# GpSimd sums tile 13, and tiles 12 and 13 are scattered with accumulation

**Profiler page.** The page is one execution under the profiler, slowest core; times in us unless marked ns, Lnnn a source line. Parts: engine busy times, 40 slices in busy tenths (PEclk is TensorE's granted clock), DMA queues, the critical chain, the costliest instruction groups (busy, mean ns, idle before and its releaser), DMA issues.

```text
span 160.9 us, 2988 instructions
## 1 busy us (share of the span) xinstructions
PE 145.5 (90%) x795; PEld 76.2 (47%) x804; DVE 121.7 (76%) x260; ACT 102.4 (64%) x205; POOL 112.7 (70%) x140
## 2 busy tenths in 40 slices
PE   6896789999997999999999999999999999999900
PEld 2484445555552555444444444444444444466400
DVE  4736789879586757798888988988768777799930
ACT  6958849598784698769778787654544545534400
POOL 6342677787839634359999999959559598888640
PEclk9999999999999999999999999999999999999995
DMA  4897649675794697446997977977754744815040
GB/s 173 312 311 197 251 93 351 174 219 145 225 367 133 187 202 267 96 82 91 123 124 139 135 107 128 143 110 135 102 79 75 109 76 58 127 10 126 2 164 32
DMA packets 32303, 24.05 MB, mean 150 GB/s; under 512 B 24736, under 2 KB 24736, under 8 KB 32288
## 3 DMA queue, kind: packets, MB, share of 16 engines
q1 hardware_dynamic: 28816, 15.47, 38.3%
q0 software_dynamic: 3328, 8.39, 27.5%
q10 hardware_dynamic: 144, 0.01, 0.1%
HBM read 9.71 MB, written 8.39 MB: 112 GB/s over the span
## 4 chain that ended last, share of the span: by engine, by line
PE 68%; DVE 17%; issue 4%; POOL 3%; ACT 3%; DVEq 1%; POOLq 0%; ACTq 0%
PE ps_ya L727 9%; PE ps_h L702 9%; PE ps_h L704 9%; PE ps_ya L732 9%; PE ps_h L703 9%; PE ps_ya L728 9%; PE ps_ya L774 7%; DVE wt L956 4%; PE ps_q L761 2%; PE ps_x L621 2%; POOL out_dram L400 2%; DVE ffn_max L1149 1%; DVE sil L1107 1%; ACT wt L473 1%; DVE a_t L1120 1%
## 5 line engine op out<-in xcount | busy, mean ns | idle before, releaser
L702 PE MATMUL ps_h<-wt,x_t 128*128 (+1 forms) x76 | 28.8, 379 | 0.5 <-DVE x_t L977 0.5
L703 PE MATMUL ps_h<-wt,x_t 128*128 (+1 forms) x76 | 28.8, 379 | 0.0
L704 PE MATMUL ps_h<-wt,x_t 128*128 (+1 forms) x76 | 28.8, 379 | 0.0
L727 PE MATMUL ps_ya<-wt,a_t 128*128 (+1 forms) x72 | 27.3, 379 | 1.2 <-DVE a_t L1120 1.1
L728 PE MATMUL ps_ya<-wt,a_t 128*128 (+1 forms) x72 | 27.3, 379 | 0.0
L396 POOL DMA_INDIRECT out_dram<-ctx_sb,row_of x12 | 22.0, 1830 | 2.3 <-issue 2.3
L1064 DVE SCALAR_TENSOR_TENSOR xg<-ps_ya,y_coef,xg 128x512 f32 (+1 forms) x18 | 13.5, 750 | 11.5 <-PE ps_ya L732 9.8
L335 POOL DMA_INDIRECT xg<-in_x_dram,row_of x16 | 16.1, 1004 | 6.2 <-issue 3.8
L732 PE MATMUL ps_ya<-wt,a_t 128*128 (+1 forms) x72 | 18.6, 379 | 0.0
L534 ACT ACTIVATE ctx_sb<-xg,mv 128x512 f32<-128x512 f32 x16 | 11.5, 721 | 11.1 <-DVE mv L1080 9.3
L344 POOL TENSOR_TENSOR rs<-ve,half 128x1 f32<-128x1 f32 x16 | 12.0, 751 | 9.2 <-DVE ve L967 5.0
(11 more groups left out here) (177 smaller groups left out, 305.1 us busy)
## 6 DMA issues: line engine op xcount, KB each, us to landing
out_dram<-bias_row SPq DMA_DIRECT2D x4, 1024.0 KB, 5.8
ctx_sb<-in_ctx_dram SPq DMA_DIRECT2D x3, 1024.0 KB, 8.4
ctx_sb<-in_ctx_dram SPq DMA_DIRECT2D x2, 512.0 KB, 3.9
ffn_sb<-in_L_ffn_weight_dram SPq DMA_DIRECT2D x1, 1024.0 KB, 6.2
a_t<-a_nat SPq DMA_TRANSPOSE x24, 3.4
xg<-in_x_dram,row_of POOLq DMA_INDIRECT x16, 3.7
bias_in<-in_L_ffn_bias_dram SPq DMA_DIRECT2D x1, 256.0 KB, 6.4
out_dram<-ctx_sb,row_of POOLq DMA_INDIRECT x16, 5.5
```

What stands on the lines that cost most here:

```text
L702: pe.matmul(to, x_hi, hi, start=(k == 0), stop=False)
L703: pe.matmul(to, x_lo, hi, start=False, stop=False)
L704: mm = pe.matmul(to, x_hi, lo, start=False, stop=(k == K - 1))
L727: pe.matmul(ps_y, a_hi, w_at(e0, 0, k, 0, D), start=(k == 0), stop=False)
```

**Timings so far.**

- time, median of 3: 162.84 us (162.77 to 163.19)
- time of the profiled execution: 162.82 us, its span 160.9 us
- TensorE busy: 145.5 us (90%)
- VectorE busy: 121.7 us (76%)
- GpSimd busy: 112.7 us (70%)
- ScalarE busy: 102.4 us (64%)
- share of the chain that ended last: PE 68%, DVE 17%

**Reference program.**

```python
x = x + tanh(g_xattn) * swiglu_of_own_expert(layernorm(x))     # 4 experts, chosen by token id
h = layernorm(x)
x_scale = max(abs(h)) / 127;  x_q = round(h / x_scale)         # int8 levels, for each token
acc = x_q @ w_q.T                                              # int8 by int8
x = x + tanh(g_ffn) * (acc * x_scale * w_scale + bias)
```

**Patch.** For tile 13 GpSimd forms the sum, in the tail, where VectorE did. Tiles 12 and 13 are scattered with accumulation onto the bias that `out` holds; for these two `x1b` is no longer formed, and VectorE sums tile 12 from `xg`. Tiles 14 and 15 are summed and scattered as before. The bias addition of tile 15 stands behind the scatter of tile 13 in GpSimd's order.

```diff
+        SUMMED_BY_DVE = [T - 4, T - 2, T - 1]
+
+        BIASED = range(T - 2, T)
...
+        def wait_summed(eng, i):
+            if i in SUMMED_BY_DVE:
+                eng.wait_ge(o_dve, SUMMED_BY_DVE.index(i) + 1)
+            elif i >= 0:
+                eng.wait_ge(R["o"], i + 1 - len([n for n in SUMMED_BY_DVE if n < i]))
...
             def biased(i):
                 gp.wait_ge(R["x1"], i + E + (i == L))
-                after(gp, o_dve, i - 2 - BY_DVE_LAST)
                 gp.tensor_tensor(x1b[i % 3], xg[:, i, :], bias_row[:, :], ALU.add).then_inc(R["x1b"], 1)
...
-                if i < BY_DVE_LAST:
-                    gp.wait_ge(R["o"], i + 1)
+                wait_summed(gp, i)
+                if i not in BIASED:
                     gp.indirect_dma_start(out_rows, rows, o_[i % 4], None, bounds_check=N - 1,
                                           compute_op=ALU.add).then_inc(scattered[i % 4], 16)
                 else:
-                    gp.wait_ge(o_dve, i - BY_DVE_LAST + 1)
                     gp.indirect_dma_start(out_rows, rows, o_[i % 4], None, bounds_check=N - 1,
                                           oob_is_err=False).then_inc(scattered[i % 4], 16)
...
             for s in range(J):
-                if BY_DVE_LAST <= s - 5 < T:
-                    biased(s - 5)
...
             biased(L - 1)
             x1_rstd(L - 1)
             rounded(L - 1)
+            summed(L - 2)
+            x1_rstd(L)
+            scatter(L - 2)
             biased(L)
-            x1_rstd(L)
-            for i in range(L - 2, T):
-                scatter(i)
+            scatter(L - 1)
+            scatter(L)
...
             def second_scaled(i):
                 dve.wait_ge(R["xs"], i + 1)
-                if i - 2 < BY_DVE_LAST:
-                    after(dve, R["o"], i - 1)
-                else:
-                    dve.wait_ge(o_dve, i - 1 - BY_DVE_LAST)
+                wait_summed(dve, i - 2)
...
             def summed(i):
                 dve.wait_ge(R["yt"], i + 1 + (i == L))
-                dve.wait_ge(R["x1b"], i - BY_DVE_LAST + 1)
+                x1 = xg[:, i, :]
+                if i in BIASED:
+                    dve.wait_ge(R["x1b"], i - BIASED[0] + 1)
+                    x1 = x1b[i % 3]
                 dve.wait_ge(scattered[i % 4], 16 * (i // 4))
-                dve.tensor_tensor(o_[i % 4], yt[i % 2], x1b[i % 3], ALU.add).then_inc(o_dve, 1)
+                dve.tensor_tensor(o_[i % 4], yt[i % 2], x1, ALU.add).then_inc(o_dve, 1)
...
             last_rounded()
-            summed(L - 2)
             second_scaled(L - 1)
             summed(L - 1)
             second_scaled(L)
```

**Estimate beforehand.** TensorE bounds the loop up to 143.5 us, then GpSimd's queue the tail: VectorE gains at most 0.1 us, the last scatter starts 0.5 to 0.8 us later, so 162.84 becomes about 163.5 us; range 163.0 to 164.0.

**After the run.** Change in run time: +1.0%.

| | before | after |
|---|---|---|
| time, median of 6 | 162.89 us (162.62 to 163.26) | 164.49 us (164.18 to 164.93) |
| ratio, 95% interval | | 1.0101 (1.0077 to 1.0125) |
| time of the profiled execution, its span | 162.82, 160.9 us | 164.19, 162.1 us |
| VectorE busy | 121.7 us | 122.5 us |
| GpSimd busy | 112.7 us | 113.0 us |

The kernel became 1.0% slower: 1.60 us by the medians. VectorE has one addition less to do, and is busy 0.8 us longer.

A forecast was written before the change was run, and what follows sets the result against it.

The forecast's parts named there:

- the loop would gain nothing from two bias additions fewer: Loop, up to 143.5 us: TensorE sets the pace, GpSimd waits for ScalarE, so the two lost additions are worth nothing.
- VectorE's missing sum: VectorE's tail: one addition of 0.68 us fewer, but tile 14's scaling needs TensorE's product; at most 0.1 us gained.
- the rounding of tile 14 would slip by 0.16 us: GpSimd's tail: tile 12's accumulating scatter adds 0.86 us, eats 0.70 us of waiting; rounding slips to 148.15 us.
- GpSimd's queue would set the end: GpSimd's tail fills up; the last scatter, also behind tile 14's scatter, starts 0.5 to 0.8 us later.
- the one on VectorE: VectorE's last sum waits for tile 15's bias addition, ending at 153.93 us; it ends about 154.67 instead of 154.18.

The follow-up runs named there:

- tile 12's part alone: Against the kernel before: only tile 12 is scattered with accumulation and loses its bias addition; tail order as before. 162.71 us, ratio 0.9979.

**Why the prediction was wrong.**

The main cause of the measured 1.6 us is one instruction of VectorE. Its sum of tile 14 took 2.39 us in place of 0.69, because GpSimd's bias addition of tile 15 had been moved beside it (151.45 to 153.25 us in the trace, the sum from 151.43 to 153.82). Less its own 0.69 us, the sum got to its data at about 153.13 us, an estimate, when that addition was nearly over. With the bias addition left out, and GpSimd's other work as in the change, the sum took 0.69 us and the kernel 1.0002 times the time of before (0.9981 to 1.0024). With a memset of the same tile in its place, which reads nothing, the sum took 0.69 us too and the kernel 0.9996 times (0.9976 to 1.0017). With the bias addition one place earlier, ahead of the accumulating scatter of tile 13, the sum took 0.76 us beside that scatter.

Before the change the same bias addition stood beside VectorE's reduction, which reads one tile, and neither was longer for it. Rows of the trace of before, GpSimd's first and VectorE's reduction last; the first three show tile 12's plain scatter and what followed it, for a point below:

```profile
144.42 1.03 POOL L400 DMA_INDIRECT out_dram<-ctx_sb,row_of  x1 [0.30 <-issue]
145.46 1.30 POOL L373 TENSOR_TENSOR ctx_sb<-xg,bias_row 128x512 f32<-128x512 f32 x1
146.69 0.59 POOL L383 TENSOR_TENSOR rs<-ve,half 128x1 f32<-128x1 f32 x1
...
148.64 1.27 POOL L373 TENSOR_TENSOR ctx_sb<-xg,bias_row 128x512 f32<-128x512 f32 x1
148.78 0.69 DVE L1087 TENSOR_REDUCE amax<-ctx_sb 128x1 f32<-128x512 f32 x1 [0.17 <-ACT ctx_sb L534]
```

Of the change's moves, then, the one that cost was this: GpSimd's sum of tile 13 and the scatter of tile 13, now with accumulation, were put ahead of the bias addition, so the addition met the sum of tile 14, which reads two tiles.

The Trainium skill, "SBUF — State Buffer", section "Who interferes with whom", has a rule for it: a VectorE instruction with two SBUF inputs contends with a GpSimd instruction that reads SBUF, not with one that only writes it, and whoever comes second waits until the other is done. The memset run and the run without the addition agree with it (0.69 us both times), and in the change's own trace the sum did wait until the addition was nearly done (2.39 us). Which of the two came first there can't be told from the rows: they put the start of the sum 0.02 us ahead of that of the addition, and a GpSimd row that stands behind a scatter begins before the scatter's row ends (151.45 against 151.95 us). That the two engines share a way of reading is the Trainium skill's account; the runs here show which pairs of instructions stall, and not the wires.

Point by point:

- That the loop would gain nothing from two bias additions fewer held: where the first of them had stood, GpSimd's idle time ahead of its next instruction grew from 0.45 to 1.76 us, and with the bias addition of tile 15 left out as well the kernel was no faster than before (1.0002). That VectorE's missing sum would bring at most 0.1 us held too: the scaling of tile 14 began 1.18 us behind the start of its product before (149.88 to 151.06 us) and 1.17 us after (149.47 to 150.64 us).
- That the rounding of tile 14 would slip by 0.16 us, because an accumulating scatter takes 1.83 us and not 0.97, failed. The 1.83 us was the mean of the loop's scatters; that of tile 12 took 1.55 us in the changed kernel (144.03 us), and the plain one 1.03 us before. From the scatter's start to the end of the power behind it there were 3.38 us after and 2.86 us before: 0.52 us more, where 0.86 was reckoned. The idle time ahead of the rounding took it up and shrank from 0.70 to 0.16 us. With tile 12's part alone the time was 0.9979 of before (0.9944 to 1.0014).
- That GpSimd's queue would set the end, with the last scatter 0.5 to 0.8 us later, did not hold in the changed kernel: there GpSimd waited 1.38 us for VectorE ahead of the scatter of tile 14. The queue itself was reckoned well: from the end of the power for tile 15 to the end of the bias addition 3.28 us were forecast and 3.19 us measured (150.06 to 153.25 us), though its terms were off: the issue ahead of the scatter took 0.30 us and not 0.19, the scatter 1.59 us and not 1.83. And it is a limit behind the first one: once the bias addition no longer met the sum, with scatter and bias addition swapped, the last scatter came 0.40 us later than before and the kernel took 163.54 us, 1.0047 times before (1.0025 to 1.0069).
- The step that failed is the one on VectorE: "VectorE's last sum, which began at 153.49 and took 0.69, waits for that addition". It carried every VectorE instruction over at its old length and let the two engines meet only at a semaphore. The bias addition had been over for 1.38 us (153.25 to 154.63) when the last sum began; what held that sum up was the sum of tile 14 in front of it, which took 1.70 us longer. The forecast was 0.66 us of loss, and 1.60 was measured. The direction was right, but in part by luck: the loss came by a stall that the forecast did not have, and not by the queue that it named.

The warning stood in the trace of before. In the loop VectorE's subtraction of two SBUF tiles (L1116) took 693 ns at its shortest and 969 ns at its longest. It and GpSimd's rounding (L378) at two places of that trace:

```profile
65.22 0.69 POOL L378 TENSOR_SCALAR ctx_sb<-ctx_sb,rtot 128x512 f32<-128x512 f32 x1 [0.62 <-DVE rtot L1096]
...
66.58 0.69 DVE L1116 TENSOR_TENSOR a_nat<-sil,a_nat 128x512 f16<-128x512 f32 x1
...
78.91 0.68 POOL L378 TENSOR_SCALAR ctx_sb<-ctx_sb,rtot 128x512 f32<-128x512 f32 x1
79.16 0.97 DVE L1116 TENSOR_TENSOR a_nat<-sil,a_nat 128x512 f16<-128x512 f32 x1
```

At 66.58 us the rounding was over (65.91) and the subtraction took 0.69 us. At 79.16 us the rounding ran until 79.59, and the subtraction took 0.97 us: it ended 0.54 us after the rounding did, as the long sum in the tail ended 153.82 - 153.25 = 0.57 us after the bias addition. All twelve subtractions follow this: 0.95 to 0.97 us where 0.42 to 0.43 us of the rounding were left, 0.80 to 0.84 us where 0.26 to 0.29 us were left, 0.69 us where none was. At 79.16 us VectorE started 0.25 us behind GpSimd, and it was VectorE that waited. It works the other way round too:

```profile
68.31 0.77 POOL L353 TENSOR_SCALAR xn<-xg,nm,rs 128x512 f32<-128x512 f32 x1
...
82.12 0.66 DVE L980 TENSOR_TENSOR x_nat<-xn,x_nat 128x512 f16<-128x512 f32 x1
82.33 1.09 POOL L353 TENSOR_SCALAR xn<-xg,nm,rs 128x512 f32<-128x512 f32 x1
```

Here VectorE came first, by 0.21 us, and kept its 0.66 us, and GpSimd's normalisation took 1.09 us in place of 0.77.

**What to carry to other kernels.**

When work of GpSimd moves, look not only at its queue and the semaphores but at what VectorE runs in the place it moves to: a VectorE instruction that reads two tiles of SBUF and a GpSimd instruction that reads SBUF don't run beside each other here, and the second one pays with nearly the whole remaining length of the first (0.28 us for 0.43 us left, in the loop; 1.70 us in the tail). Find such pairs before the change by the spread of one line's durations: 693 to 969 ns for one shape was enough of a sign. Two kinds of pair cost VectorE nothing. Its sum of two SBUF tiles took 0.69 us beside a GpSimd memset, which only writes. Its scaling, with one tile from SBUF and one from PSUM, took 0.75 us beside the whole bias addition (151.02 us, with the addition put ahead of the scatter), as it did with GpSimd idle (151.06 us, before).

**What the runs showed of the hardware that was not expected.**

- An instruction of GpSimd that stands right behind an accumulating scatter is recorded as begun before the scatter is over, and looks longer. The bias addition took 1.27 us behind a power and 1.80 to 1.84 us behind such a scatter, whose record it overlapped by 0.50 to 0.54 us. In the change VectorE's sum was held from 151.43 us on, and the stall lasted 1.70 us, more than the addition's own 1.27. So the overlapped part counts in it; what GpSimd does in that part no run here shows.
- So the start of the next row does not give the cost of an accumulating scatter in GpSimd's queue. A bias addition starts 1.01 us behind such a scatter's start (144.03 to 145.04 us) and 1.04 us behind a plain one's (144.42 to 145.46 us), yet it and the power behind it end 0.52 us later. Another scatter starts 1.89 us behind it (151.84 to 153.73 us, with bias addition and scatter swapped).
- Issuing a scatter, with or without accumulation, hardly held up a VectorE sum of two SBUF tiles: 0.76 us in place of 0.69, with the 1.59 us of an accumulating scatter over all but its first 0.04 us, and 0.69 us beside a plain one (151.84 us, before).
